# Attention scores evicted in halves of 128x512, each engine half of a pair, and the exponential of a_log four steps later

## The chip, the cores and the metric

The kernel runs on the 8 cores of one Trainium2 chip, without collectives. Each batch of 4 is computed by two cores, and each core writes one half of its batch's 1024 tokens. The metric is the device time of the slowest core in microseconds. A core has TensorE (PE, with weight loads shown as PEld), VectorE (DVE), ScalarE (ACT), GpSimd (POOL) and SyncE (SP), which run on their own and meet at semaphores.

## The reference, cut to what matters

A block of four layers: attention, experts, a state-space layer, experts again. Only attention is changed.

```python
x = x + attn(_layernorm(x, axis=-1), ...)      # changed here; x is [4, 1024, 128], H = 16 heads of 8
x = x + ffn(_layernorm(x, axis=-1), ...)
x = x + ssm(_layernorm(x, axis=-1), ...)       # uses A = -exp(A_log)
x = x + ffn(_layernorm(x, axis=-1), ...)

def kernel_func(q, k):
    scores = jnp.einsum('bhqd,bhkd->bhqk', q, k) / jnp.sqrt(HD)
    w = jax.nn.relu(scores)
    return w / (jnp.sum(w, axis=-1, keepdims=True) + 1e-6)
...
out = jnp.einsum('bhqk,bhkd->bhqd', kernel_func(q, k), v)
```

## The kernel before

Attention works in 64 steps, numbered m. A step is one half of the queries (512 of them), one group of four heads and one tile of 128 keys. Eight steps with the same queries and heads, and the eight key tiles, make a block.

In a step TensorE makes the scores of four heads: four matmuls of 32x512 (L451), one in each strip of 32 rows of its array. The outputs are 128 keys by 512 queries for each head. They go to a ring of three PSUM buffers of 128x1024 (`scores`, RING = 3). A buffer holds two heads and is called a pair, numbered u, so step m has the pairs 2m and 2m+1. ScalarE or VectorE then evicts the pair through relu and the scale into SBUF (`w`, a ring of six pairs, W_RING). These are the lines L285 on ScalarE and L367 on VectorE, 128x1024 each. At last TensorE multiplies the weights with the values (L465): four matmuls, one for each head, that add up in `psO` over the eight steps of a block. `v_in` holds a column of ones beside the values, so that the sum of the weights comes along.

TensorE's order is written out: scores of step m+1, then a task if the table `tasks` has one at m, then values of step m. The scores of a pair wait until the pair three before has been evicted (`wait_relu(pe, u - RING)`). The values wait for both pairs of their step. At the end of a block ScalarE copies `psO` to `oT` (L292), behind its relus of the next step, and the values of the next block wait for that copy. TensorE turns `oT` in a task, and VectorE divides (L376 to L382).

Who evicts which pair is a rule: ScalarE takes the even one and VectorE the odd one. In twelve steps, those that follow a stage of VectorE in the table `FIRST_CHUNK`, and two more, ScalarE takes both (`ACT_HAS_BOTH`):

```python
ACT_HAS_BOTH = {FIRST_CHUNK[stage] + 1 for stage in ON_DVE} | set(range(ACT_EXTRA - 1, STEPS // 2, ACT_EXTRA))
ON_ACT = [u % 2 == 0 or u // 2 in ACT_HAS_BOTH for u in range(PAIRS)]
```

`FIRST_CHUNK` places the first part of the experts' work among the steps from 36 on: the number is the step at which a stage runs. On TensorE these are tasks: turn_heads, project_heads, turn_xn, route, turn_parts. Those of VectorE are named in `ON_DVE`. ScalarE has heads_out, xn_out, tanh and parts_out.

ScalarE also makes `neg_a`, the exponential of `a_log` (L315), at step 32. It waits there until all weights of the state-space layer are loaded, which SyncE issues as its last transfers. GpSimd then multiplies `neg_a` by -1 and goes on to its stages of the experts.

Of the kernel before, what the change touches and what calls it, by code (L numbers as in the profile page):

```python
# [15 lines left out]
P = 128  # L16
TB = S // P
HALF = S // 2
# [40 lines left out]
class Tokens:  # L59
# [27 lines left out]
    def norm(self, dve, t, out, src):  # L87
# [7 lines left out]
RING = 3  # L95
# [3 lines left out]

FIRST_CHUNK = dict(turn_heads=36, heads_out=37, project_heads=38, out_sum=39, out_stats=41, out_scale=43,
                   in_stats=46, in_norm=49, turn_xn=50, xn_out=51, xn_low=51, route=52, compare=53, rank=55, take=57, tanh=58,
                   shares=59, turn_parts=60, parts_out=61)
ON_DVE = "out_sum", "out_stats", "out_scale", "in_stats", "in_norm", "xn_low", "compare", "rank", "take", "shares"

ACT_HAS_BOTH = {FIRST_CHUNK[stage] + 1 for stage in ON_DVE} | set(range(ACT_EXTRA - 1, STEPS // 2, ACT_EXTRA))
ON_ACT = [u % 2 == 0 or u // 2 in ACT_HAS_BOTH for u in range(PAIRS)]  # L110
PLACE = [sum(ON_ACT[v] == ON_ACT[u] for v in range(u)) for u in range(PAIRS)]

# [23 lines left out]
def attention(nc, k, a, ff):  # L138

    with ExitStack() as ctx:  # L140
# [35 lines left out]
        low_of = {"k": 0, "q": 1}  # L176
        v_place = (psO[:, :], scores[2][:, 0:HALF])

        def wait_relu(eng, u):
            eng.wait_ge(act_relu if ON_ACT[u] else dve_relu, PLACE[u] + 1)  # L180

        def wait_split(eng, which, g, half):

# [83 lines left out]
        @block.scalar  # L267
        def _(act):
            act.dma_start(k.ident[:, :], a["ident"]).then_inc(k.ident_loaded, 16)
            act.dma_start(k.minus_half[:, :], a["minus_half"]).then_inc(k.half_loaded, 16)  # L270
            for dst, name in ((w_qk["k"][:, :, :], "w_k"), (w_qk["q"][:, :, :], "w_q"), (w_v[:, :], "w_v")):
                act.dma_start(dst, a[name]).then_inc(weights_loaded, 16)

            def v_out(h):

                act.wait_ge(ones_set, 1)
                act.wait_ge(v_projected, h + 1)
                out = v_in[:, h * CT:(h + 1) * CT, 0:H * VW].rearrange("p t (h c) -> p t h c", c=VW)[:, :, :, 0:HD]
                act.copy(out, v_place[h].rearrange("p (t h d) -> p t h d", t=CT, d=HD)).then_inc(v_ready, 1)

            def relu(u):
                act.wait_ge(scored, u + 1)
                if u >= W_RING:
                    act.wait_ge(valued, (u - W_RING) // 2 + 1)
                act.activation(w[:, u % W_RING], scores[u % RING][:, :].rearrange("p (h q) -> p h q", h=2), ACT.Relu,  # L285
                               scale=SCALE).then_inc(act_relu, 1)

            def o_out(b):
                act.wait_ge(valued, (b + 1) * TB)
                if b >= 2:  # L290
                    act.wait_ge(o_turned, b - 1)
                act.copy(oT[:, b % 2], psO[:, :]).then_inc(o_copied, 1)  # L292

            for h in range(HALVES):
                act.wait_ge(xn_turned, h + 1)
                act.copy(xnT[:, halves[h]], scores[0][:, halves[h]]).then_inc(xnT_ready, 1)
            def compact_high(n):
                act.wait_ge(projected, len(FIRST) + n + 1)
                act.copy(two_terms[:, n, 0], psM[:, :]).then_inc(high_ready, 1)

            for n in range(len(FIRST)):
                act.wait_ge(projected, n + 1)
                act.copy(high[:, n], first_place[n]).then_inc(high_ready, 1)
            compact_high(0)
            v_out(0)
            v_out(1)
            for m in range(STEPS + 1):
                for u in (2 * m, 2 * m + 1):
                    if u < PAIRS and ON_ACT[u]:
                        relu(u)  # L310
                if m and m % TB == 0:
                    o_out(m // TB - 1)
                if m == STEPS // 2:
                    act.wait_ge(k.ssm_weights_loaded, k.ssm_weights_total)
                    act.activation(k.neg_a[:, :, :], k.a_log[:, :, :], ACT.Exp).then_inc(k.exp_a, 1)  # L315
                kind, *what = tasks.get(m - 1, ("",))
                if kind == "compact":
                    compact_high(COMPACT.index(tuple(what)))
                for stage in ff.act_stages:
                    if FIRST_CHUNK[stage] == m:  # L320
                        ff.act_stages[stage](act, 0)
                if m == STEPS - 3:
                    act.preload_act_table_set("silu_and_others")

        @block.vector
        def _(dve):
# [33 lines left out]
                split(n)  # L360
            compact_low(0)

            def relu(u):
                dve.wait_ge(scored, u + 1)
                if u >= W_RING:
                    dve.wait_ge(valued, (u - W_RING) // 2 + 1)
                dve.tensor_scalar(w[:, u % W_RING], scores[u % RING][:, :].rearrange("p (h q) -> p h q", h=2), SCALE, 0.0,  # L367
                                  ALU.mult, ALU.max).then_inc(dve_relu, 1)

            step = Chain(o_steps)  # L370
# [12 lines left out]
                                  ALU.mult).then_inc(o_done, 1)  # L383

            for m in range(STEPS + 1):
                for u in (2 * m, 2 * m + 1):
                    if u < PAIRS and not ON_ACT[u]:
                        relu(u)
                kind, *what = tasks.get(m - 1, ("",))
                if kind == "turn":  # L390
                    normalise(*what)
                if kind == "compact":
                    compact_low(COMPACT.index(tuple(what)))
                for stage in ff.dve_stages:
                    if FIRST_CHUNK[stage] == m:
                        ff.dve_stages[stage](dve, 0)
# [3 lines left out]
        def _(pe):  # L400
# [33 lines left out]
            def score(m):  # L434
# [3 lines left out]
                wait_split(pe, "k", g, kt // CT)  # L438
                for pair in range(2):
                    u = 2 * m + pair  # L440
                    if u >= RING:
                        wait_relu(pe, u - RING)
                    elif u == 0:
                        pe.wait_ge(xnT_ready, HALVES)
                    elif u == 1:
                        pe.wait_ge(first_split, len(FIRST))
                    else:
                        pe.wait_ge(v_ready, HALVES)
                    for j in range(2):
                        r = slice((2 * pair + j) * STRIP, (2 * pair + j + 1) * STRIP)  # L450
                        mm = pe.matmul(scores[u % RING][:, j * HALF:(j + 1) * HALF], qk["k"][r, g, kt * P:(kt + 1) * P],  # L451
                                       qk["q"][r, g, halves[half]], start=True, stop=True)
                    mm.then_inc(scored, 1)

            def values(m):

                g, kt, b = m // TB % GROUPS, m % TB, m // TB
                if kt == 0:
                    pe.wait_ge(v_ready, HALVES)
                    if b:  # L460
                        pe.wait_ge(o_copied, b)
                wait_relu(pe, 2 * m)
                wait_relu(pe, 2 * m + 1)
                for j in range(HG):
                    mm = pe.matmul(psO[j * STRIP:(j + 1) * STRIP, :], v_in[:, kt, (g * HG + j) * VW:(g * HG + j) * VW + STRIP], w[:, (2 * m + j // 2) % W_RING, j % 2],  # L465
                                   start=(kt == 0), stop=(kt == TB - 1))
                mm.then_inc(valued, 1)
# [1275 lines left out]
```

## Time and profile before

| what | us |
|---|---|
| median of 3 runs | 365.95 |
| lowest and highest run | 353.06, 375.09 |
| the profiled execution, its own time | 350.26 |
| its span (slowest core, core 0) | 348.5 |
| spans of the 8 cores | 343.3 to 348.5 |
| busy in the span: PE, DVE, ACT, POOL | 302.2, 232.0, 209.4, 149.3 |

The span runs from a core's first instruction to its last, and the rest of the time lies around it. Busy times of matmuls are modelled and overlap, so a busy TensorE is not one at its peak. The time line is the view that shows it: the distance from one start to the next is what a group of matmuls costs. Attention runs from 17 us to 137 us of the span.

### The profile page before, as it was taken

How to read it: one execution, taken by the hardware profiler on the slowest of the kernel's cores; microseconds unless marked ns; L12 is line 12 of the kernel's file. 1: busy time of each engine (PE TensorE's matmuls, PEld its weight loads, DVE VectorE, ACT ScalarE, POOL GpSimd, SP SyncE). 2: the span in 40 equal slices, each digit the busy share in tenths (PEclk: the TensorE clock that was granted, in tenths of full speed). 3: DMA queues.
4: the chain of work that ended last, by engine and by line, in shares of the span. 5: the costliest groups of instructions: out<-in, count | busy, mean ns of one | idle time of the engine just before them, and what ended most of it. 6: DMA issues, size and time to landing. Idle time of an engine off the chain costs nothing. (4 is left out here: it accounts for less than half of the span.)

```text
span 348.5 us, 4839 instructions; the slowest of 8 cores (343.3 to 348.5 us)
## 1 busy us (share of the span) xinstructions
PE 302.2 (87%) x1557; PEld 149.9 (43%) x1557; DVE 232.0 (67%) x432; ACT 209.4 (60%) x316; POOL 149.3 (43%) x122
## 2 busy tenths in 40 slices
PE   7999999979889987989988995976648999988993
PEld 3522223222332422756665552323225555455771
DVE  5378586756667555387963238875997997856552
ACT  1367667654678785343444364689859999401651
POOL 4000008972031000194448031896669897410652
PEclk9999999998999999899999996799677999999997
DMA  5043428340000000000000022032302332000001
GB/s 136 0 105 100 100 48 263 84 118 0 2 0 2 0 3 1 2 1 0 0 3 0 0 47 81 36 113 78 145 8 71 103 107 74 2 0 1 0 2 30
DMA packets 15754, 16.27 MB, mean 47 GB/s; under 512 B 4209, under 2 KB 9906, under 8 KB 15730
## 3 DMA queue, kind: packets, MB, share of 16 engines
q1 hardware_dynamic: 15010, 15.31, 15.9%
q10 hardware_dynamic: 720, 0.66, 0.8%
q8 instruction: 13, 0.21, 0.2%
q14 instruction: 11, 0.09, 0.1%
HBM read 11.90 MB, written 0.39 MB: 35 GB/s over the span
## 5 line engine op out<-in xcount | busy, mean ns | idle before, releaser
L285 ACT ACTIVATE att_w<-att_scores 128x1024 f32<-128x1024 f32 x76 | 75.5, 1025 | 30.6 <-PE att_scores L451 30.6
L367 DVE TENSOR_SCALAR att_w<-att_scores 128x1024 f32<-128x1024 f32 x52 | 63.7, 1225 | 35.7 <-PE att_scores L451 35.5
L809 POOL TENSOR_TENSOR ffn_hidden_low<-ffn_hidden,ffn_hidden_high 128x512 fp32r<-128x512 f32 x30 | 38.5, 1290 | 88.8 <-ACT ffn_hidden_high L830 88.7
L465 PE MATMUL att_psO<-att_w,att_v_in 128*32 128x512 f32 x512 | 69.3, 614 | 4.9 <-ACT att_oT L292 2.3
L451 PEld LDWEIGHTS att_scores<-att_q,att_k 32*128 32x128 f32 x256 | 17.5, 183 | 57.8 <-issue 53.8
L451 PE MATMUL att_scores<-att_q,att_k 32*128 32x512 f32 x256 | 38.8, 499 | 3.2 <-ACT att_w L285 2.8
L1332 POOL TENSOR_TENSOR ssm_part<-ssm_state,ssm_c_all 128x1024 f32<-128x1024 f32 x15 | 35.4, 2368 | 6.9 <-DVE ssm_state L1465 6.9
L865 DVE TENSOR_TENSOR ffn_silu<-ffn_silu,ffn_psC 128x512 f32<-128x512 f32 x24 | 16.4, 684 | 25.4 <-PE ffn_psC L918 23.4
L823 ACT ACTIVATE ffn_silu<-ffn_psP 128x512 f32<-128x512 f32 x30 | 18.0, 600 | 24.9 <-PE ffn_psP L690 24.9
L1184 POOL TENSOR_TENSOR ssm_feed<-ssm_dx,ssm_b_all 128x1024 f32<-128x1024 f32 x12 | 28.1, 2365 | 7.0 <-DVE ssm_feed L1451 4.3
L1598 PE MATMUL ssm_psX<-ssm_part,ident 128*128 128x512 f32 x60 | 31.0, 614 | 0.0
L830 ACT CAST ffn_hidden_high<-ffn_hidden 128x512 fp32r<-128x512 f32 x30 | 18.6, 619 | 10.8 <-DVE ffn_hidden L870 9.8
L870 DVE TENSOR_TENSOR ffn_hidden<-ffn_silu,ffn_psG 128x512 f32<-128x512 f32 x30 | 20.5, 686 | 6.0 <-PE ffn_psG L690 4.9
L1394 ACT ACTIVATE ssm_psD<-ssm_suffix,neg_a 128x512 f32<-128x512 f32 x32 | 20.4, 678 | 5.7 <-PEq L742 3.0
L1451 DVE SCALAR_TENSOR_TENSOR ssm_feed<-ssm_psD,ssm_feed 128x512 f32<-128x512 f32 x32 | 20.4, 686 | 4.9 <-ACT ssm_psD L1394 4.5
L1547 PEld LDWEIGHTS ssm_psX<-ident,ssm_scaled 128*128 128x128 f32 x104 | 13.5, 147 | 20.5 <-issue 11.2
L1403 ACT ACTIVATE ssm_scaled<-ssm_dx_turned,ssm_b_columns 128x256 f32<-128x256 f32 x52 | 22.0, 494 | 0.0
L1547 PE MATMUL ssm_psX<-ident,ssm_scaled 128*128 128x128 f32 x104 | 16.4, 285 | 6.0 <-ACT ssm_scaled L1403 6.0
L249 POOL TENSOR_TENSOR xn<-xn,b_out 128x1024 f32<-128x1024 f32 x1 | 2.4, 2377 | 43.5 <-DMA part_rows<-in_part_rows 43.5
L465 PEld LDWEIGHTS att_psO<-att_w,att_v_in 128*32 128x32 f32 x512 | 10.7, 109 | 22.2 <-issue 17.4
L690 PE MATMUL ffn_psP<-ffn_xnT_high,w_high 128*128 128x512 f32 x30 | 15.7, 524 | 4.5 <-DVE ffn_hidden L870 3.2
L1465 DVE TENSOR_TENSOR_SCAN ssm_state<-ssm_suffix,ssm_carry,ssm_psX 128x512 f32<-128x512 f32 x14 | 17.8, 1277 | 2.1 <-PE ssm_psX L1547 1.7
(243 smaller groups left out, 529.2 us busy)
## 6 DMA issues: line engine op xcount, KB each, us to landing
ssm_c_all<-bc_rows SPq DMA_DIRECT2D x16, 256.0 KB, 3.7
ssm_b_all<-bc_rows SPq DMA_DIRECT2D x12, 256.0 KB, 3.9
att_k<-att_two_terms SPq DMA_DIRECT2D x28, 64.0 KB, 2.1
att_q<-att_two_terms SPq DMA_DIRECT2D x28, 64.0 KB, 2.1
w<-in_fc SPq DMA_DIRECT2D x1, 1024.0 KB, 9.5
x<-in_x SPq DMA_DIRECT2D x2, 256.0 KB, 4.1
w<-in_fc SPq DMA_DIRECT2D x1, 512.0 KB, 5.8
conv_w<-in_conv_w SPq DMA_DIRECT2D x1, 512.0 KB
```

What stands on the lines that cost most here:

```text
L285: act.activation(w[:, u % W_RING], scores[u % RING][:, :].rearrange("p (h q) -> p h q", h=2), ACT.Relu, scale=SCALE).then_inc(act_relu, 1)
L367: dve.tensor_scalar(w[:, u % W_RING], scores[u % RING][:, :].rearrange("p (h q) -> p h q", h=2), SCALE, 0.0, ALU.mult, ALU.max).then_inc(d ...
L451: mm = pe.matmul(scores[u % RING][:, j * HALF:(j + 1) * HALF], qk["k"][r, g, kt * P:(kt + 1) * P], qk["q"][r, g, halves[half]], start=True ...
L465: mm = pe.matmul(psO[j * STRIP:(j + 1) * STRIP, :], v_in[:, kt, (g * HG + j) * VW:(g * HG + j) * VW + STRIP], w[:, (2 * m + j // 2) % W_RI ...
L809: pool.tensor_tensor(hidden_low[:, n % RING_H], hidden[:, n % RING_H], hidden_high[:, n % RING_H].bitcast(F32), ALU.subtract).then_inc(low ...
L870: dve.tensor_tensor(hidden[:, n % RING_H], silu[:, s % 2], psG[s % 2][:, :], ALU.mult).then_inc(hidden_ready, 1)
L1184: pool.tensor_tensor(self.feed[:, i % SSM_RING], self.dx[:, :, cols], b, ALU.mult).then_inc(self.pool_feed, 1)
L1332: pool.tensor_tensor(part_place(n), state[:, OWN_AT[n] % SSM_RING], c, ALU.mult).then_inc(pool_out, 1)
L1394: act.activation(out, span, ACT.Exp, scale=k.neg_a[:, e, n:n + 1]).then_inc(decay_ready, 1)
L1403: ins = act.mul(scaled[:, place % 2, t], dx_turned[:, t], b_columns[:, t, n:n + 1])
L1547: mm = pe.transpose(psF[e][:, t * P:(t + 1) * P], scaled[:, place % 2, t, e * P:(e + 1) * P], k.ident[:, :])
L1598: mm = pe.matmul(psY[e][:, :], k.ident[:, :], part_place(n)[:, e], start=False, stop=(n == MN - 1))
```

## The change

Scores are handed over matmul by matmul. A half, numbered q, is one head's 128x512; step m has the halves 4m to 4m+3. Each of the four score matmuls now waits for its own half of the buffer, and reports its own completion. The two relus work on 128x512, and the values wait head by head. Who evicts which half stands in a table: in an ordinary step ScalarE has the first half of each pair and VectorE the second. `HALVES_ON_ACT` names the steps in which ScalarE has one, three or four. Over all steps ScalarE has 151 halves and VectorE 105; before it was 76 and 52 pairs. The stages of `FIRST_CHUNK` move by up to two steps, and the exponential is made at step 36.

```diff
-FIRST_CHUNK = dict(turn_heads=36, heads_out=37, project_heads=38, out_sum=39, out_stats=41, out_scale=43,
-                   in_stats=46, in_norm=49, turn_xn=50, xn_out=51, xn_low=51, route=52, compare=53, rank=55, take=57, tanh=58,
+FIRST_CHUNK = dict(turn_heads=35, heads_out=37, project_heads=40, out_sum=41, out_stats=42, out_scale=43, in_stats=46,
+                   in_norm=49, turn_xn=50, xn_out=51, xn_low=51, route=52, compare=52, rank=54, take=57, tanh=57,
                    shares=59, turn_parts=60, parts_out=61)
-ACT_HAS_BOTH = {FIRST_CHUNK[stage] + 1 for stage in ON_DVE} | set(range(ACT_EXTRA - 1, STEPS // 2, ACT_EXTRA))
-ON_ACT = [u % 2 == 0 or u // 2 in ACT_HAS_BOTH for u in range(PAIRS)]
-PLACE = [sum(ON_ACT[v] == ON_ACT[u] for v in range(u)) for u in range(PAIRS)]
+HALF_SETS = {2: (True, False, True, False), 3: (True, False, True, True), 4: (True, True, True, True), 1: (False, False, True, False)}
+HALVES_ON_ACT = {2: 1, 4: 3, 9: 1, 13: 3, 14: 3, 16: 3, 22: 3, 27: 3, 31: 3, 32: 3, 36: 1, 38: 3, 40: 3, 41: 3, 42: 3,
+                 44: 4, 47: 4, 48: 3, 49: 3, 53: 4, 54: 3, 56: 3, 57: 3, 58: 3, 59: 3, 63: 3}
+ON_ACT = [on for m in range(STEPS) for on in HALF_SETS[HALVES_ON_ACT.get(m, 2)]]
+PLACE = [sum(ON_ACT[v] == ON_ACT[q] for v in range(q)) for q in range(2 * PAIRS)]
...
-            def relu(u):
-                act.wait_ge(scored, u + 1)
+            def relu(q):
+                u, j = divmod(q, 2)
+                act.wait_ge(scored, q + 1)
                 if u >= W_RING:
                     act.wait_ge(valued, (u - W_RING) // 2 + 1)
-                act.activation(w[:, u % W_RING], scores[u % RING][:, :].rearrange("p (h q) -> p h q", h=2), ACT.Relu,
-                               scale=SCALE).then_inc(act_relu, 1)
+                act.activation(w[:, u % W_RING, j], scores[u % RING][:, halves[j]], ACT.Relu, scale=SCALE).then_inc(act_relu, 1)
...
-                if m == STEPS // 2:
+                if m == STEPS // 2 + 4:
                     act.wait_ge(k.ssm_weights_loaded, k.ssm_weights_total)
...
                     for j in range(2):
+                        if u >= RING:
+                            wait_relu(pe, 2 * (u - RING) + j)
                         r = slice((2 * pair + j) * STRIP, (2 * pair + j + 1) * STRIP)
-                        mm = pe.matmul(scores[u % RING][:, j * HALF:(j + 1) * HALF], qk["k"][r, g, kt * P:(kt + 1) * P],
-                                       qk["q"][r, g, halves[half]], start=True, stop=True)
-                    mm.then_inc(scored, 1)
+                        pe.matmul(scores[u % RING][:, halves[j]], qk["k"][r, g, kt * P:(kt + 1) * P],
+                                  qk["q"][r, g, halves[half]], start=True, stop=True).then_inc(scored, 1)
...
-                wait_relu(pe, 2 * m)
-                wait_relu(pe, 2 * m + 1)
                 for j in range(HG):
+                    wait_relu(pe, 4 * m + j)
```

On TensorE, at the scores of step 7 (L451) and the values of step 6 (L465), the order with the semaphores that each matmul waits for was this:

```order
L451 MATMUL att_scores<-att_q,att_k 128x512 [waits att_dve_relu,att_strips_loaded0,att_first_split]
L451 MATMUL att_scores<-att_q,att_k 128x512
L451 MATMUL att_scores<-att_q,att_k 128x512 [waits att_act_relu]
L451 MATMUL att_scores<-att_q,att_k 128x512
L465 MATMUL att_psO<-att_w,att_v_in 32x512 [waits att_dve_relu,att_act_relu]
L465 MATMUL att_psO<-att_w,att_v_in 32x512 x3
```

The same place after the change, with the lines L455 and L467:

```order
L455 MATMUL att_scores<-att_q,att_k 128x512 [waits att_act_relu,att_strips_loaded0,att_first_split]
L455 MATMUL att_scores<-att_q,att_k 128x512 [waits att_dve_relu]
L455 MATMUL att_scores<-att_q,att_k 128x512 [waits att_act_relu]
L455 MATMUL att_scores<-att_q,att_k 128x512 [waits att_dve_relu]
L467 MATMUL att_psO<-att_w,att_v_in 32x512 [waits att_act_relu]
L467 MATMUL att_psO<-att_w,att_v_in 32x512 [waits att_dve_relu]
L467 MATMUL att_psO<-att_w,att_v_in 32x512 [waits att_act_relu]
L467 MATMUL att_psO<-att_w,att_v_in 32x512 [waits att_dve_relu]
```

Every one of the eight matmuls now waits for the half that it needs, where three did before.

On ScalarE, around the exponential, before the change (from the relu of step 31 on; the number in `scores` is the ring's buffer):

```order
L285 ACTIVATE att_w<-att_scores2 128x1024
L285 ACTIVATE att_w<-att_scores1 128x1024
L292 COPY att_oT<-att_psO 128x512
L315 ACTIVATE neg_a<-a_log 128x32
L285 ACTIVATE att_w<-att_scores0 128x1024
```

And after it (from the copy of step 32 on):

```order
L295 COPY att_oT<-att_psO 128x512
L289 ACTIVATE att_w<-att_scores0 128x512
L289 ACTIVATE att_w<-att_scores1 128x512
L289 ACTIVATE att_w<-att_scores2 128x512
L289 ACTIVATE att_w<-att_scores0 128x512
L289 ACTIVATE att_w<-att_scores1 128x512
L289 ACTIVATE att_w<-att_scores2 128x512
L289 ACTIVATE att_w<-att_scores1 128x512
L318 ACTIVATE neg_a<-a_log 128x32
```

The exponential stood right behind the copy at the end of block 3; seven relus of steps 33 to 36 now lie between the two.

On VectorE, at the stages out_sum (`ffn1_y`), out_stats and out_scale (`ffn1_yn`), before the change (steps 39 to 43):

```order
L601 TENSOR_TENSOR ffn1_y<-att_psM,xn 128x512
L367 TENSOR_SCALAR att_w<-att_scores2 128x1024
L73 BN_STATS ffn1_out_stats<-ffn1_y 128x6 x4
L76 BN_AGGR ffn1_out_moments<-ffn1_out_stats 128x2 x4
L79 TENSOR_SCALAR ffn1_out_var_eps<-ffn1_out_moments 128x4
L367 TENSOR_SCALAR att_w<-att_scores0 128x1024
L613 SCALAR_TENSOR_TENSOR ffn1_yn<-ffn1_y,ffn1_out_moments,gamma 128x128 x4
```

And after it (steps 41 to 43):

```order
L603 TENSOR_TENSOR ffn1_y<-att_psM,xn 128x512
L371 TENSOR_SCALAR att_w<-att_scores0 128x512
L73 BN_STATS ffn1_out_stats<-ffn1_y 128x6 x4
L76 BN_AGGR ffn1_out_moments<-ffn1_out_stats 128x2 x4
L79 TENSOR_SCALAR ffn1_out_var_eps<-ffn1_out_moments 128x4
L371 TENSOR_SCALAR att_w<-att_scores2 128x512
L371 TENSOR_SCALAR att_w<-att_scores0 128x512
L615 SCALAR_TENSOR_TENSOR ffn1_yn<-ffn1_y,ffn1_out_moments,gamma 128x128 x4
```

Before, VectorE had no eviction in step 42, behind the statistics. Now the statistics run in step 42, and the two halves of step 43 stand right behind them.

## Rows read from the trace of the kernel before

**Rows 1.** The page's head: the span and the range of the cores.

```profile
span 348.5 us, 4839 instructions; the slowest of 8 cores (343.3 to 348.5 us)
```

**Rows 2.** Stretch, length, busy us (instructions): PE, PEld, DVE, ACT, POOL; clock, DMA share, GB/s.

```profile
20.00:137.00 117.00, 109.59 (x826) 34.59 (x824) 78.39 (x119) 81.43 (x90) 28.70 (x34) 0.99 0.23 59
```

**Rows 3.** Time line, ordinary steps: start, length, engine, line, operation, [idle before it <-releaser].

```profile
49.35 0.51 PE L451 MATMUL att_scores<-att_q,att_k 32*128 32x512 f32 x4
...
49.79 1.06 PE L465 MATMUL att_psO<-att_w,att_v_in 128*32 128x512 f32 x8
49.89 1.02 ACT L285 ACTIVATE att_w<-att_scores 128x1024 f32<-128x1024 f32 x1 [0.71 <-PE att_scores L451]
49.94 1.22 DVE L367 TENSOR_SCALAR att_w<-att_scores 128x1024 f32<-128x1024 f32 x1 [0.45 <-PE att_scores L451]
...
50.79 0.68 PE L451 MATMUL att_scores<-att_q,att_k 32*128 32x512 f32 x4
...
51.40 1.07 PE L465 MATMUL att_psO<-att_w,att_v_in 128*32 128x512 f32 x8
...
52.39 0.51 PE L451 MATMUL att_scores<-att_q,att_k 32*128 32x512 f32 x4
```

**Rows 4.** Time line, step 42, where ScalarE has both pairs.

```profile
94.94 2.85 ACT L285 ACTIVATE att_w<-att_scores 128x1024 f32<-128x1024 f32 x3 [0.71 <-PE att_scores L451]
...
95.83 0.69 PE L451 MATMUL att_scores<-att_q,att_k 32*128 32x512 f32 x4
...
97.03 1.07 PE L465 MATMUL att_psO<-att_w,att_v_in 128*32 128x512 f32 x8 [0.50 <-ACT att_w L285]
```

**Rows 5.** Time line, TensorE and then ScalarE, at the boundary of step 24.

```profile
60.54 0.64 PE L451 MATMUL att_scores<-att_q,att_k 32*128 32x512 f32 x4
61.35 1.07 PE L465 MATMUL att_psO<-att_w,att_v_in 128*32 128x512 f32 x8 [0.17 <-ACT att_oT L292]
...
60.66 0.59 ACT L292 COPY att_oT<-att_psO 128x512 f32<-128x512 f32 x1
61.15 1.03 ACT L285 ACTIVATE att_w<-att_scores 128x1024 f32<-128x1024 f32 x1
```

**Rows 6.** Time line of TensorE, then ScalarE, then a stretch, at the exponential.

```profile
77.58 0.49 PE L451 MATMUL att_scores<-att_q,att_k 32*128 32x512 f32 x2 [1.78 <-ACT att_w L285]
78.01 0.66 PE L472 MATMUL att_psM<-ident,att_oT 128*128 128x128 f32 x4
78.59 1.94 PE L465 MATMUL att_psO<-att_w,att_v_in 128*32 128x512 f32 x8
...
82.58 0.51 PE L451 MATMUL att_scores<-att_q,att_k 32*128 32x512 f32 x4
...
76.39 0.23 ACT L315 ACTIVATE neg_a<-a_log 128x32 f32<-128x32 f32 x1 [2.18 <-DMA keep<-in_keep]
...
78.50:82.50 4.00, 4.00 (x22) 0.69 (x20) 2.63 (x5) 1.02 (x1) 1.95 (x5) 0.57 0.00 0
```

**Rows 7.** Time line: the last steps on core 0, then core 3's exponential and last steps.

```profile
134.20 0.50 PE L451 MATMUL att_scores<-att_q,att_k 32*128 32x512 f32 x2 [0.72 <-ACT att_w L285]
...
135.22 1.96 PE L465 MATMUL att_psO<-att_w,att_v_in 128*32 128x512 f32 x16
...
73.80 0.23 ACT L315 ACTIVATE neg_a<-a_log 128x32 f32<-128x32 f32 x1 [0.26 <-DMA keep<-in_keep]
...
131.08 1.96 PE L465 MATMUL att_psO<-att_w,att_v_in 128*32 128x512 f32 x16
```

**Rows 8.** Time line of VectorE: 128x512 with an operand in PSUM, in the experts.

```profile
160.41 0.69 DVE L630 TENSOR_TENSOR ffn_xnT_low<-ffn_psX,ffn_xnT_high 128x512 fp32r<-128x512 f32 x1
161.02 0.68 DVE L865 TENSOR_TENSOR ffn_silu<-ffn_silu,ffn_psC 128x512 f32<-128x512 f32 x1
```

**Rows 9.** Time line of VectorE: the statistics of out_stats.

```profile
93.65 0.86 DVE L73 BATCH_NORM_STATS2 ffn_out_stats<-ffn_y 128x6 f32<-128x128 f32 x4
```

More of the change, by code:

```diff
@@ L177, in attention, with wait_relu @@
         v_place = (psO[:, :], scores[2][:, 0:HALF])
-        def wait_relu(eng, u):
-            eng.wait_ge(act_relu if ON_ACT[u] else dve_relu, PLACE[u] + 1)
+        def wait_relu(eng, q):
+            eng.wait_ge(act_relu if ON_ACT[q] else dve_relu, PLACE[q] + 1)
         def wait_split(eng, which, g, half):
@@ L307, in _ @@
             for m in range(STEPS + 1):
-                for u in (2 * m, 2 * m + 1):
-                    if u < PAIRS and ON_ACT[u]:
-                        relu(u)
+                for q in range(4 * m, 4 * m + 4):
+                    if q < 2 * PAIRS and ON_ACT[q]:
+                        relu(q)
                 if m and m % TB == 0:
                     o_out(m // TB - 1)
-                if m == STEPS // 2:
+                if m == STEPS // 2 + 4:
                     act.wait_ge(k.ssm_weights_loaded, k.ssm_weights_total)
@@ L361, in _, with relu @@
             compact_low(0)
-            def relu(u):
-                dve.wait_ge(scored, u + 1)
+            def relu(q):
+                u, j = divmod(q, 2)
+                dve.wait_ge(scored, q + 1)
                 if u >= W_RING:
                     dve.wait_ge(valued, (u - W_RING) // 2 + 1)
-                dve.tensor_scalar(w[:, u % W_RING], scores[u % RING][:, :].rearrange("p (h q) -> p h q", h=2), SCALE, 0.0,
+                dve.tensor_scalar(w[:, u % W_RING, j], scores[u % RING][:, halves[j]], SCALE, 0.0,
                                   ALU.mult, ALU.max).then_inc(dve_relu, 1)
@@ L385, in _ @@
             for m in range(STEPS + 1):
-                for u in (2 * m, 2 * m + 1):
-                    if u < PAIRS and not ON_ACT[u]:
-                        relu(u)
+                for q in range(4 * m, 4 * m + 4):
+                    if q < 2 * PAIRS and not ON_ACT[q]:
+                        relu(q)
                 kind, *what = tasks.get(m - 1, ("",))
@@ L440, in score @@
                     u = 2 * m + pair
-                    if u >= RING:
-                        wait_relu(pe, u - RING)
-                    elif u == 0:
+                    if u == 0:
                         pe.wait_ge(xnT_ready, HALVES)
@@ L446, in score @@
                         pe.wait_ge(first_split, len(FIRST))
-                    else:
+                    elif u < RING:
                         pe.wait_ge(v_ready, HALVES)
                     for j in range(2):
+                        if u >= RING:
+                            wait_relu(pe, 2 * (u - RING) + j)
                         r = slice((2 * pair + j) * STRIP, (2 * pair + j + 1) * STRIP)
-                        mm = pe.matmul(scores[u % RING][:, j * HALF:(j + 1) * HALF], qk["k"][r, g, kt * P:(kt + 1) * P],
-                                       qk["q"][r, g, halves[half]], start=True, stop=True)
-                    mm.then_inc(scored, 1)
+                        pe.matmul(scores[u % RING][:, halves[j]], qk["k"][r, g, kt * P:(kt + 1) * P],
+                                  qk["q"][r, g, halves[half]], start=True, stop=True).then_inc(scored, 1)
             def values(m):
```

## Prediction

> **What bounds the kernel now.** I read the page first, then the attention stretch in the time line of TensorE, ScalarE and VectorE, then the same places on other cores. The span is 348.5 us, the slowest of cores that range from 343.3 [rows 1]. The change lies in attention. There, from 20 to 137 us, TensorE is busy 109.6 of 117 us, VectorE 78.4 and ScalarE 81.4 [rows 2]. TensorE sets the pace, but it is not dense. Call S(m) the four score matmuls of step m and V(m) its value matmuls. TensorE runs S(m+1), sometimes a task, then V(m). Undisturbed, S lasts 49.79 - 49.35 = 0.44 and V lasts 50.79 - 49.79 = 1.00, so a step could take 1.43. It takes 1.44 and 1.60 in turn (S starts at 49.35, 50.79, 52.39) [rows 3]. Those tenths, and larger holes at some steps, are what the change can win.
>
> A step's end follows two rules. V(m) starts at S(m+1)+0.44+T, where T is a task, or at S(m)+D, where D is the time until the weights of step m are there and TensorE has reacted. The later one counts. If x is the time from S(m) to S(m+1), the next one is x' = max(1.43+T, D+1.00-x). A late step so makes the next one cheap, and a task (a turn takes 78.59 - 78.01 = 0.58 or more, this one partly at the lower clock [rows 6]) hides a late D.
>
> **The parts of the change.** (1) *Ordinary steps.* Now VectorE starts its pair 0.59 after S (49.94 - 49.35), works 1.22, and V starts at 51.40, so D = 51.40 - 49.35 = 2.05 [rows 3]. Then x' = 3.05 - x: 1.43 and 1.61 alternate, mean 1.52, which is what the rows show. After the change VectorE takes two halves. The trace has no relu of 128x512; the nearest are VectorE instructions of 128x512 on PSUM that last 0.68 to 0.69 and follow each other after 161.02 - 160.41 = 0.61 [rows 8]. TensorE's reaction to one attached wait I take as 0.06: ScalarE ends at 49.89+1.02 = 50.91 and the second pair of scores starts at 50.79+0.68-0.51 = 50.96. The other end is 0.15: in [rows 4] three evictions take 2.85, so the first two end at 94.94 + (2.85-1.02)/2 + 1.02 = 96.88, and V starts at 97.03. There V has a separate wait ahead of its first matmul; in the new order each of the four has one attached, hence 0.06. So D = 0.59+0.61+0.69+0.06 = 1.95, x' = 2.95 - x, the mean of 1.43 and 1.52 is 1.475. I put 38 steps in this class (64, less seven block boundaries and some 19 after tasks or unequal shares): 38 x 0.045 = 1.7 us. With a reaction of 0.15 it is 38 x 0 = 0. Fewer ordinary steps also come in a run (a late neighbour gives the excess back), which is worth up to 38 x 0.025 = 1 us more. **I take 2.4, range 0 to 3.4.** The ring of three PSUM buffers no longer holds the second pair: its halves are free at 0.59+0.69+0.06 = 1.34, before the next S.
>
> (2) *Steps where ScalarE has more.* Now twelve steps give both pairs to ScalarE. Such a V starts 97.03 - 95.83 = 1.20 after S [rows 4], 0.76 more than 0.44; it shows in full at steps 11, 42, 44 and 58 (4 x 0.76 = 3.0), more at boundaries (below), and not where a task or late step covers it. After the change twenty steps have three halves on ScalarE and three steps have four. ScalarE's copy of 128x512 lasts 0.59 and the next instruction starts 61.15 - 60.66 = 0.49 after it [rows 5]. D is 0.54+0.98+0.59+0.06 = 2.17 for three halves, 2.66 for four; x' after a 1.43 is 1.74 and 2.23. Uncovered threes are steps 4, 13, 27, 31, 38, 42, 58: 7 x 0.3 = 2.1. The fours at 44, 47, 53 follow late steps or a task and cost about 0.3, 0.2, 0. Step 43 keeps two halves on VectorE behind the statistics of out_stats: their first part lasts 0.86 [rows 9], and with its sequels they start at 1.3 after S(42), so VectorE comes free some 1.2 after S(43) and costs about 0.5. Sum 3.1 against 3.0. **Gain 0, range -2 to +1.**
>
> (3) *Block boundaries* (m = 8, 16, ... 56). V waits for the copy of psO, which waits for the V before: V starts 61.35 - 60.54 = 0.81 after S, 0.37 over [rows 5]. This stays. Now five cost 0.38 and two, with both pairs on ScalarE, some 1.2: together 4.3. After, five boundaries have three halves. The copy stands behind them, so ScalarE begins it at 0.54+3x0.49 = 2.01, and D = 2.01+0.59+0.10 = 2.70, x' up to 2.27 (0.84 over). Two plain ones 0.8, 16 and 32 at 0.84, 40 covered by the projection task, 48 and 56 about 0.7: 3.9. **Gain 0.4.** At step 63 TensorE waits 0.72 for ScalarE behind its table load [rows 7]; a half is shorter by 1.02-0.59 = 0.43. **Gain 0.4.**
>
> (4) *Exponential of a_log.* ScalarE waits 2.18 us for the last weight transfer and runs it at 76.39; two relus stand behind it, and TensorE loses 1.78 us. Then the granted clock is 0.57 on average between 78.5 and 82.5, most of it at 1.2 GHz, where TensorE had just stood idle. From 78.01 to 82.58 a turn, V, S and V take 4.57; at full clock 0.58+1.00+0.44+1.00 = 3.02, so 1.55 is lost [rows 6]. Sum 3.3. It can be read in another way too: core 3, whose wait is short (0.26), ends attention at 131.08+1.96, core 0 at 135.22+1.96: 4.1 earlier, and those cores are the ones near 343.3 [rows 1, 7]. Four steps later is 4 x 1.47 plus a turn and a heads transpose, 7 us: about 80 us against a transfer landing at 76.4. SyncE does not wait for attention at that point, so the landing stays. Behind the exponential, GpSimd scales the result and prepares parts; its first stage of the experts is needed at step 42, some 10 us later, so 7 us of delay costs nothing there. If that cover were gone it would cost up to 7 us on GpSimd, not on TensorE. **I take 3.7, between the two readings; range 0** (if a core without the wait is as slow) **to 4.1.**
>
> (5) *What is only longer.* 151 halves x 0.49 on ScalarE is 74 us, 105 x 0.61 on VectorE is 64; neither comes near the 117. Moved stages of the first chunk (projection two steps later, others by one) keep their work; I cost them at nothing because a task on TensorE adds the same T wherever it stands, and up to 0.5 if a stage is late.
>
> Sum: 2.4 + 0 + 0.4 + 0.4 + 3.7 = 6.9. All of it comes through: what follows attention takes 348.5 - 137.2 = 211.3 on core 0 and 343.3 - 133.0 = 210.3 on core 3 [rows 1, 7], whenever attention ends. The profiled execution took 350.26, its span and 1.8 us around it: 350.3 - 6.9 = **343.4 us**.
>
> *A rule against the change.* When the four scores start together, ScalarE starts at +0.54 for the first pair and VectorE at +0.59 for the second [rows 3]: one more increment costs about 0.05 at most, and the second halves stand behind the first anyway, so the rows say nothing is lost. The Trainium skill (TensorE: Matmul & The Clock Gate, The cost: per-tile semaphore tail) says that increments by concurrent matmuls serialize at about 26 ns each and advises one on the last. An estimate from that page would put the fourth half 0.08 later than the first.
>
> **The rivals.** *The halves give nothing* (0.30): VectorE's second half is late by 0.1, by a reaction of 0.15 or a longer pitch, and only part 4 remains. For it: VectorE has less room per step than ScalarE. Against: 0.61 and 0.06 come from rows. 350.3 - 3.7 = 346.6. *Serial handover* (0.06): every score matmul reports one at a time and the last reports 0.15 later (3 x 0.05). D grows by 0.15, x by 0.075, x 38 = 2.9: 343.4 + 2.9 = 346.3. The rule above is this rival. *The change does not remove the wait* (0.04): the transfer lands after the new place too; 343.4 + 3.7 = 347.1. *Slower* (0.08): the added waits, five more per step net of those merged, each cost TensorE's queue time and pull the four value matmuls apart. For it: all four start together now with one wait. Against: the third score matmul has an attached wait and still starts within the 0.51 of the four [rows 3]. At 0.045 us each, 64 x 5 x 0.045 = 14.4 us: 343.4 + 14.4 = 357.8. It decides from 6.9/320 = 0.022 us per wait on (no gain left).
>
> **How the numbers follow.** The forecast, attention 5 to 11 us shorter, has 0.52; its own range is 339.5 to 345.5. The measurement tells about 2%, 7 us, from no change. The forecast sits on that border: 0.45 of chance for faster (most of its half above 7, nearly none of the rivals), 0.08 slower, 0.47 within. The runs shown lie above the profiled execution: median 365.95, lowest 353.06. If the changed kernel's runs lie as far up as the median, 343.4 becomes 359; I keep the profiled scale for the value and let the range reach there. Low end: parts at their best, 3.4+1+0.8+4.1 = 9.3, and 3 more for late steps that a neighbour covers after all: 338. High end 359.
>
> **What would show it.** Right: in ordinary stretches S to S of 1.43 to 1.52; no TensorE wait near 75 us and a granted clock of 1.00 from 72 to 90 us; last V near 129.5 on core 0; relus of 0.59 and 0.69. Wrong: S lasting over 0.5 with nothing awaited (waits cost queue time), VectorE halves more than 0.65 apart, boundaries over 1.3, a new clock drop, or a tail other than 210 to 212 us.

## The result, and the profile after

The changed kernel's profiled execution took 341.74 us where that of before took 350.26. Timed in turn on one chip, the change is at 0.967 of the time of before [0.9628, 0.9711]; a second run of it gave 341.27 us against 353.76, ratio 0.9659 [0.9617, 0.9701]. (Some executions, whatever the kernel, have cores that run some per cent longer at a lower clock; they are left out, and where only such were had, the whole time is given as unmeasured.) The forecast was 343.4 us within 338 to 359, a ratio of 0.980: the direction was right and the size too small.

The page's head after, beside [rows 1], and two groups of its costliest instructions (busy us, mean ns of one, then the idle time before them):

```profile
span 339.8 us, 5026 instructions; the slowest of 8 cores (337.3 to 339.8 us)
...
L289 ACT ACTIVATE att_w<-att_scores 128x512 f32<-128x512 f32 x151 | 79.8, 606 | 22.0 <-PE att_scores L455 21.6
L371 DVE TENSOR_SCALAR att_w<-att_scores 128x512 f32<-128x512 f32 x105 | 68.3, 687 | 21.7 <-PE att_scores L455 19.4
```

The cores are now within 2.5 us of each other, where they were 5.2 apart. The halves last 0.606 and 0.687 us, as taken (0.59 and 0.69). The stretches of core 0, beside [rows 2] (columns as there):

```profile
20.00:129.00 109.00, 104.57 (x825) 31.21 (x818) 81.78 (x169) 85.10 (x164) 28.77 (x34) 1.00 0.24 63
72.00:90.00 18.00, 17.36 (x143) 5.78 (x144) 13.42 (x29) 13.79 (x29) 4.52 (x8) 1.00 0.02 3
```

Attention fits in 109 us where it needed 117, and in the stretch that held the wait the granted clock stays at 1.00. Ordinary steps on core 0, TensorE first and then ScalarE and VectorE, beside [rows 3] (S and V are the score and the value matmuls of a step):

```profile
50.88 0.51 PE L455 MATMUL att_scores<-att_q,att_k 32*128 32x512 f32 x4
51.32 1.07 PE L467 MATMUL att_psO<-att_w,att_v_in 128*32 128x512 f32 x8
...
52.31 0.51 PE L455 MATMUL att_scores<-att_q,att_k 32*128 32x512 f32 x4
52.75 1.08 PE L467 MATMUL att_psO<-att_w,att_v_in 128*32 128x512 f32 x8
...
53.77 0.50 PE L455 MATMUL att_scores<-att_q,att_k 32*128 32x512 f32 x4
...
51.41 1.08 ACT L289 ACTIVATE att_w<-att_scores 128x512 f32<-128x512 f32 x2 [0.37 <-PE att_scores L455]
...
51.45 2.72 DVE L371 TENSOR_SCALAR att_w<-att_scores 128x512 f32<-128x512 f32 x4 [0.17 <-PE att_scores L455]
```

S to S is now 1.43 and 1.46 in turn. V starts 0.44 after S each time, so its first matmul is never late; in every second step its last one is, by 0.03 in the matmul records. It waits for VectorE's second half. S lasts 0.51 with four waits as with two. The boundaries of steps 16 and 24, beside [rows 5]:

```profile
45.74 0.50 PE L455 MATMUL att_scores<-att_q,att_k 32*128 32x512 f32 x4
46.99 1.06 PE L467 MATMUL att_psO<-att_w,att_v_in 128*32 128x512 f32 x8 [0.75 <-issue]
47.99 0.51 PE L455 MATMUL att_scores<-att_q,att_k 32*128 32x512 f32 x4
...
58.65 0.51 PE L455 MATMUL att_scores<-att_q,att_k 32*128 32x512 f32 x4
59.47 1.06 PE L467 MATMUL att_psO<-att_w,att_v_in 128*32 128x512 f32 x8 [0.31 <-issue]
60.47 0.51 PE L455 MATMUL att_scores<-att_q,att_k 32*128 32x512 f32 x4
```

With three halves on ScalarE (step 16) V starts 1.25 after S and S to S is 2.25; with two (step 24) 0.82 and 1.82. The exponential and the last steps, beside [rows 6, 7]:

```profile
78.18 0.22 ACT L318 ACTIVATE neg_a<-a_log 128x32 f32<-128x32 f32 x1
...
124.24 0.50 PE L455 MATMUL att_scores<-att_q,att_k 32*128 32x512 f32 x2
125.11 0.50 PE L455 MATMUL att_scores<-att_q,att_k 32*128 32x512 f32 x2 [0.37 <-ACT att_w L289]
125.54 0.66 PE L474 MATMUL att_psM<-ident,att_oT 128*128 128x128 f32 x4
126.12 1.99 PE L467 MATMUL att_psO<-att_w,att_v_in 128*32 128x512 f32 x16
```

The exponential waits for nothing, on this core and on the seven others (77.7 to 79.1 us). At step 63 the wait is 0.37 where it was 0.72, and the last values start 9.1 us earlier than at 135.22. Of these 9.1, 8.1 are attention; the rest is that this execution began attention earlier.

The best measure of attention is the time from the first value matmul to the last, as nothing of loading or of the tail is in it. In us by core, 0 to 7, from start to start, counted from the matmul records ("on all" means within 0.1):

| kernel | first to last value matmul |
|---|---|
| before | 116.1 113.5 116.8 112.7 115.7 113.9 115.8 113.5 |
| only the exponential moved | 112.3 on all |
| halves and exponential, tables of before | 110.5 on all |
| the change | 108.0 on all |
| two halves at the boundaries too | 106.4 on all |
| fewer steps with three halves | 105.5 on seven, 106.1 on one |

### The profile page after: what moved, and what is told of

Same layout as the page of the kernel before. It is cut to its first block and busy times, and to the rows that moved or that the text cites. A ratio compares the mean times of both kernels' runs of the same rounds, so it can differ in the third digit from the quotient of the medians.

```text
span 339.8 us, 5026 instructions; the slowest of 8 cores (337.3 to 339.8 us)
## 1 busy us (share of the span) xinstructions
PE 296.7 (87%) x1557; PEld 145.5 (43%) x1557; DVE 236.0 (69%) x485; ACT 213.1 (63%) x391; POOL 149.4 (44%) x122
## 5 line engine op out<-in xcount | busy, mean ns | idle before, releaser
L289 ACT ACTIVATE att_w<-att_scores 128x512 f32<-128x512 f32 x151 | 79.8, 606 | 22.0 <-PE att_scores L455 21.6
L371 DVE TENSOR_SCALAR att_w<-att_scores 128x512 f32<-128x512 f32 x105 | 68.3, 687 | 21.7 <-PE att_scores L455 19.4
L467 PE MATMUL att_psO<-att_w,att_v_in 128*32 128x512 f32 x512 | 70.7, 604 | 3.3 <-issue 3.3
L455 PEld LDWEIGHTS att_scores<-att_q,att_k 32*128 32x128 f32 x256 | 13.0, 181 | 53.7 <-issue 52.7
L455 PE MATMUL att_scores<-att_q,att_k 32*128 32x512 f32 x256 | 33.6, 495 | 0.8 <-ACT att_v_in L282 0.4
L467 PEld LDWEIGHTS att_psO<-att_w,att_v_in 128*32 128x32 f32 x512 | 11.9, 108 | 21.1 <-issue 12.1
```

Of the source, the lines that this page charges most:

```text
L289: act.activation(w[:, u % W_RING, j], scores[u % RING][:, halves[j]], ACT.Relu, scale=SCALE).then_inc(act_relu, 1)
L371: dve.tensor_scalar(w[:, u % W_RING, j], scores[u % RING][:, halves[j]], SCALE, 0.0, ALU.mult, ALU.max).then_inc(dve_relu, 1)
L455: pe.matmul(scores[u % RING][:, halves[j]], qk["k"][r, g, kt * P:(kt + 1) * P], qk["q"][r, g, halves[half]], start=True, stop=True).then_i ...
```

## Experiments: the exponential

**Its move alone.** The kernel before, with one line changed:

```diff
-                if m == STEPS // 2:
+                if m == STEPS // 2 + 4:
```

> The kernel before with one edit: the exponential of a_log at step 36 instead of 32; pairs and tables as before. Theory (the wait of ScalarE and the clock drop behind it are a part of their own, worth 3.7 us, and the halves are worth the rest): no TensorE wait near 75 us, granted clock 1.00 from 72 to 90 us, from the first to the last value matmul 112.5 us on every core (116.1 on core 0 of before, 112.7 on its core 3), span near 344.5, ratio 0.985 to 0.99. Rival (the slow cores are slow for another reason): span above 346.5, ratio above 0.995.

It took 347.6 and 347.9 us, the kernel before on the same chip 352.2 to 353.7: some 5 us less. Core 0 and core 3 of this kernel, ScalarE's time line:

```profile
79.95 0.22 ACT L315 ACTIVATE neg_a<-a_log 128x32 f32<-128x32 f32 x1
...
80.01 0.22 ACT L315 ACTIVATE neg_a<-a_log 128x32 f32<-128x32 f32 x1
```

There is no wait, and all eight cores have the same 112.3 us. On core 0 that is 116.1 - 112.3 = 3.8 us of attention, almost what I took (3.7). On core 3, whose wait had been 0.26, it is 0.4. The profiled executions are only 350.26 - 347.91 = 2.4 apart.

**The change with the exponential put back.**

```diff
-                if m == STEPS // 2 + 4:
+                if m == STEPS // 2:
```

> The changed kernel with one edit undone: the exponential at step 32 again. Theory: attention now comes to step 32 earlier than before (value matmuls of step 32 at 72.6 instead of 74.3 us) while the transfer still lands between 73.8 and 77.2, so the wait is 1 to 4 us long, the clock falls again on the cores with a wait over about 1.7 us, and the span is 343 to 346 against 339.8. Rival (a faster eviction covers the wait): span under 341.5.

It ran at 347.35 and 348.11 us, 6 us over the change's 341.0 to 341.8. Its cores took from 337.3 to 345.4 us. ScalarE and the stretch of the lost time, core 7:

```profile
77.46 0.23 ACT L318 ACTIVATE neg_a<-a_log 128x32 f32<-128x32 f32 x1 [4.05 <-DMA keep<-in_keep]
...
72.00:90.00 18.00, 14.04 (x96) 4.19 (x92) 9.55 (x18) 9.13 (x19) 6.69 (x10) 0.81 0.19 39
```

And ScalarE on core 1:

```profile
72.52 0.26 ACT L318 ACTIVATE neg_a<-a_log 128x32 f32<-128x32 f32 x1
```

Waits by core 0 to 7: 3.78, none, 1.87, 3.49, 3.43, 1.11, 3.37, 4.05. Attention: 113.0, 108.0, 109.6, 113.3, 112.6, 108.8, 112.5, 113.7. Two things follow. A kernel with faster attention reaches the exponential earlier while the transfer lands when it did, so the same line costs more: at most 2.9 us of wait before, 4.05 here. And the kernel's time is that of its slowest core, so it takes the longest of eight waits, while core 1 is as fast as in the change.

The clock belongs to it. From 72 to 90 us the mean granted clock is 1.00 on cores 1, 5 and 2 (no wait, 1.11, 1.87), 0.91 on 6, 4 and 0 (3.37, 3.43, 3.78), and 0.81 on 3 and 7 (3.49, 4.05). In the kernel before, cores 4, 6, 0 and 2 (1.83 to 2.91) show 0.91 and the others (0.26 to 1.42) show 1.00. A wait of about 1.85 is thus found on both sides.

## Experiments: the halves and the tables

**The change with the tables of before.** The stages of `FIRST_CHUNK` as before, and four halves on ScalarE in just the twelve steps that gave it both pairs:

```diff
-HALVES_ON_ACT = {2: 1, 4: 3, 9: 1, 13: 3, 14: 3, 16: 3, 22: 3, 27: 3, 31: 3, 32: 3, 36: 1, 38: 3, 40: 3, 41: 3, 42: 3,
-                 44: 4, 47: 4, 48: 3, 49: 3, 53: 4, 54: 3, 56: 3, 57: 3, 58: 3, 59: 3, 63: 3}
+HALVES_ON_ACT = {m: 4 for m in {FIRST_CHUNK[stage] + 1 for stage in ON_DVE} | set(range(ACT_EXTRA - 1, STEPS // 2, ACT_EXTRA))}
```

> The changed kernel with the old rule and the old stage table: ordinary steps two halves each, the twelve steps in which ScalarE had both pairs give it all four halves, FIRST_CHUNK as before; exponential at step 36. Theory (sharing every pair shortens ordinary steps; the table only trims): steps S to S of 1.43 to 1.46 in ordinary stretches, fours at 11, 42, 44, 58 at 2.2, boundaries 40 and 56 at about 2.7, in all 1.5 us over the changed kernel, span 341 to 342. Rival (the gain comes from the tuned table): ordinary steps 1.5 and more, span 343 or more.

344.13 and 344.30 us, 110.5 us of attention. So the halves are worth 112.3 - 110.5 = 1.8 us, and the tables 2.5, of which I had expected 1.5. Step 40 shows what the tables do: the boundary with all four halves on ScalarE, on core 3,

```profile
85.06 0.74 PE L454 MATMUL att_scores<-att_q,att_k 32*128 32x512 f32 x4
86.81 1.07 PE L466 MATMUL att_psO<-att_w,att_v_in 128*32 128x512 f32 x8 [1.01 <-issue]
87.81 0.50 PE L454 MATMUL att_scores<-att_q,att_k 32*128 32x512 f32 x4
```

costs 2.75, and the projection task stands at another step (2.53 there). In the change it stands at this boundary and covers the wait: 1.72 and 2.52 for the same two steps, 1.0 us less. The cover is worth 0.8 of it (a boundary with three halves costs 2.25 uncovered, an ordinary step 1.43) and one half fewer on ScalarE 0.5 (2.25 for 2.75); the third half at step 38 takes 0.3 back. The sums of S to S on core 3, from the matmul records:

| stretch | halves alone | tables |
|---|---|---|
| first V to step 34 | -1.6 | +0.8 |
| steps 35 to 41 | -0.2 | -1.0 |
| steps 42 to 62 | +0.3 | -2.3 |
| end | -0.3 | -0.1 |

Most of what the tables give lies from step 42 on, where fours became threes or twos: steps 42 and 58 now cost 0.25 over an ordinary step where each cost 0.76, and the fours behind the tasks of steps 50, 52 and 54, which cost 0.23 each, are gone.

**Two halves at the boundaries.** Steps 16, 32, 40, 48 and 56 taken out of the table of threes.

```diff
-HALVES_ON_ACT = {2: 1, 4: 3, 9: 1, 13: 3, 14: 3, 16: 3, 22: 3, 27: 3, 31: 3, 32: 3, 36: 1, 38: 3, 40: 3, 41: 3, 42: 3,
-                 44: 4, 47: 4, 48: 3, 49: 3, 53: 4, 54: 3, 56: 3, 57: 3, 58: 3, 59: 3, 63: 3}
+HALVES_ON_ACT = {2: 1, 4: 3, 9: 1, 13: 3, 14: 3, 22: 3, 27: 3, 31: 3, 36: 1, 38: 3, 41: 3, 42: 3,
+                 44: 4, 47: 4, 49: 3, 53: 4, 54: 3, 57: 3, 58: 3, 59: 3, 63: 3}
```

> The changed kernel with two halves on ScalarE instead of three at the block boundaries 16, 32, 40, 48 and 56. Theory (the copy of psO stands behind the third half on ScalarE): the step after 16, 32 and 56 falls from 2.25 to 1.82, after 48 by less, together 1.5 us, span about 338.3. Rival (VectorE needs the relief there, because it divides the block before): VectorE's second half is late, the steps stay above 2.1, no gain.

Step 16 on core 3:

```profile
45.98 0.50 PE L455 MATMUL att_scores<-att_q,att_k 32*128 32x512 f32 x4
46.81 1.06 PE L467 MATMUL att_psO<-att_w,att_v_in 128*32 128x512 f32 x8 [0.32 <-issue]
47.80 0.51 PE L455 MATMUL att_scores<-att_q,att_k 32*128 32x512 f32 x4
```

S to S is 1.82 where it was 2.25, and attention takes 106.4 us, 1.6 less. Its whole time stays unmeasured; the four cores at full clock took 336.0 to 339.0 us, those of the change 337.3 to 339.8.

**One report per pair.** Both relus of a pair wait for the pair's last score matmul, as before the change.

```diff
-                act.wait_ge(scored, q + 1)
+                act.wait_ge(scored, u + 1)
...
-                        pe.matmul(scores[u % RING][:, halves[j]], qk["k"][r, g, kt * P:(kt + 1) * P],
-                                  qk["q"][r, g, halves[half]], start=True, stop=True).then_inc(scored, 1)
+                        mm = pe.matmul(scores[u % RING][:, halves[j]], qk["k"][r, g, kt * P:(kt + 1) * P],
+                                       qk["q"][r, g, halves[half]], start=True, stop=True)
+                    mm.then_inc(scored, 1)
```

(VectorE's wait likewise.)

> The changed kernel, but scores are reported once for each pair, by its second matmul, as before; evictions and waits of TensorE stay in halves. Theory (the four score matmuls run side by side and end within 0.03 us, so reporting each one brings nothing; what helps is that each engine evicts half of a pair): first to last value matmul 108.0 us within 0.3. Rival 1 (the handover of each half brings the gain): 109.5 or more. Rival 2 (increments of matmuls that run side by side serialize and delay): 107.5 or less.

341.44 us in a single execution, 108.0 or 108.1 us of attention on every core, as with the change. Ordinary steps on core 3:

```profile
50.52 0.51 PE L455 MATMUL att_scores<-att_q,att_k 32*128 32x512 f32 x4
50.96 1.06 PE L468 MATMUL att_psO<-att_w,att_v_in 128*32 128x512 f32 x8
51.96 0.51 PE L455 MATMUL att_scores<-att_q,att_k 32*128 32x512 f32 x4
52.39 1.07 PE L468 MATMUL att_psO<-att_w,att_v_in 128*32 128x512 f32 x8
53.39 0.51 PE L455 MATMUL att_scores<-att_q,att_k 32*128 32x512 f32 x4
```

S to S is 1.44 and 1.43, where the change alternates between 1.43 and 1.46. The report per matmul costs some 0.02 in every second step, and nothing that the sum of attention shows. The four start together, so the handover in halves gives no earlier start either: VectorE's first half starts 0.54 after S here and 0.57 in the change (51.45 - 50.88). The Trainium skill (TensorE: Matmul & The Clock Gate, The cost: per-tile semaphore tail) says that the increments of concurrent matmuls come one after the other, and advises one on the last. The 0.02 to 0.03 point its way, and the time is untouched.

**All four waits ahead of the values.**

```diff
                 for j in range(HG):
                     wait_relu(pe, 4 * m + j)
+                for j in range(HG):
```

> The changed kernel, but the four waits of the value matmuls stand together ahead of the first of the four. Theory (a wait attached to the matmul reacts in 0.06 us, one ahead of it in 0.15 us, and only the fourth matmul has to wait for VectorE's second half): D rises by 0.09 and more in each ordinary step, so the step after a 1.43 is 1.52 to 1.58 instead of 1.45; in all first to last value matmul 109.5 to 110.5 us. Rival (the waits' place does not matter): 108.0 within 0.3.

Core 3:

```profile
49.48 0.51 PE L455 MATMUL att_scores<-att_q,att_k 32*128 32x512 f32 x4
50.05 1.07 PE L468 MATMUL att_psO<-att_w,att_v_in 128*32 128x512 f32 x8
51.04 0.51 PE L455 MATMUL att_scores<-att_q,att_k 32*128 32x512 f32 x4
51.48 1.06 PE L468 MATMUL att_psO<-att_w,att_v_in 128*32 128x512 f32 x8
52.48 0.51 PE L455 MATMUL att_scores<-att_q,att_k 32*128 32x512 f32 x4
```

V now starts 0.57 after S in every second step, because its first matmul waits for VectorE's second half, and it starts 0.15 after that half ends (49.90); in the change the fourth matmul alone waits for it and starts 0.06 after its end (52.79 for 52.73, core 0). S to S is 1.56 and 1.44, and attention takes 109.7 us: 1.7 more, about the whole worth of the halves. Its whole time stays unmeasured too.

**A whole pair to each engine.** Still halves of 128x512, but in ordinary steps ScalarE has both halves of the first pair and VectorE both of the second:

```diff
-HALF_SETS = {2: (True, False, True, False), 3: (True, False, True, True), 4: (True, True, True, True), 1: (False, False, True, False)}
+HALF_SETS = {2: (True, True, False, False), 3: (True, False, True, True), 4: (True, True, True, True), 1: (False, False, True, False)}
```

> The changed kernel, but in the ordinary steps (33 of 64) ScalarE takes both halves of the first pair and VectorE both of the second, still 128x512 each. Theory: D stays near 1.95, but the ring is now late: the fourth score matmul waits for ScalarE's second half, free 0.54+0.49+0.59+0.06 = 1.68 after S against 1.43, so it starts 0.2 late in every other ordinary step and attention grows by 33/2 x 0.2 = 3 us to 111. Rival (only the size of an eviction matters, not which engine has which): 108.0 within 0.5.

110.8 us of attention on six cores and 112.3 on cores 3 and 5. The single execution took 346.93 us, and these two are its slowest cores: from 113 to 116 us their granted clock is 0.56, where the other six have 1.00 and run the same work. What set it off is not known: TensorE was busy from 108 to 113 us, with the 12 short matmuls (128x8) of the route task among its work. So 110.8 is the figure to compare. Ordinary steps of core 3, long before that stretch:

```profile
49.89 0.51 PE L455 MATMUL att_scores<-att_q,att_k 32*128 32x512 f32 x4
50.33 1.07 PE L467 MATMUL att_psO<-att_w,att_v_in 128*32 128x512 f32 x8
51.32 0.73 PE L455 MATMUL att_scores<-att_q,att_k 32*128 32x512 f32 x4
51.98 1.07 PE L467 MATMUL att_psO<-att_w,att_v_in 128*32 128x512 f32 x8
52.98 0.51 PE L455 MATMUL att_scores<-att_q,att_k 32*128 32x512 f32 x4
```

Every second S lasts 0.73: its fourth matmul waits for ScalarE's second half of the step before, which ends at 51.51, and starts at 51.56 (matmul records), as I had expected. V stands behind it in TensorE's order and so follows 0.66 after S. S to S is 1.43 and 1.66, worse than with undivided pairs (1.43 and 1.61). So cutting the relus brings nothing by itself. What brings the gain is that both engines work on each buffer at once, so that no score matmul waits for the ring.

**Fewer steps with three halves.** Steps 4, 13, 16, 27, 31, 32, 38, 40, 48 and 56 get two halves; VectorE takes ten more.

```diff
-HALVES_ON_ACT = {2: 1, 4: 3, 9: 1, 13: 3, 14: 3, 16: 3, 22: 3, 27: 3, 31: 3, 32: 3, 36: 1, 38: 3, 40: 3, 41: 3, 42: 3,
-                 44: 4, 47: 4, 48: 3, 49: 3, 53: 4, 54: 3, 56: 3, 57: 3, 58: 3, 59: 3, 63: 3}
+HALVES_ON_ACT = {2: 1, 9: 1, 14: 3, 22: 3, 36: 1, 41: 3, 42: 3,
+                 44: 4, 47: 4, 49: 3, 53: 4, 54: 3, 57: 3, 58: 3, 59: 3, 63: 3}
```

> The changed kernel with two halves on ScalarE instead of three at the five boundaries and also at steps 4, 13, 27, 31 and 38. Theory (x' = max(1.43+T, D+1.00-x) with D = 1.95 for two and 2.17 for three): each of 4, 13, 27 and 38 gives back about 0.25 us, 31 nothing, on top of the 1.6 us of the boundaries: first to last value matmul 105.4 us, span about 337, ratio to the kernel before about 0.96. Rival (VectorE needs relief at those steps): 106.4 or more.

339.29 us (339.18 to 339.39), ratio to before 0.9601 [0.9552, 0.965], where the change on the same chip gave 341.27. Each of its four executions lies below each of the change's four (340.95 to 341.83). Attention takes 105.5 us: at four uncovered steps a third half had cost 0.25 each, and at a boundary up to 0.43, as S to S shows there (1.45 for 1.71; 1.82 for 2.25). The one core with 106.1 (core 4) waits 0.61 us at the scores of step 32 for a transfer of `att_q`. And the exponential, reached at 76.1 to 78.3 us, waits again on two cores, 0.05 and 0.69 us, here without cost to TensorE: with attention faster still, four steps are barely enough. The change itself was run again beside it:

> The changed kernel once more, beside its variants on one chip: first to last value matmul 108.0 us on every core, span 337 to 340, ratio 0.965 to 0.975.

**Both together** (fewer threes, one report per pair):

> The kernel with fewer threes and, besides, one report for each pair of scores. Reporting by pairs made ordinary steps 1.43 throughout instead of 1.43 and 1.45, and left the sum at 108.0. Theory: first to last value matmul 105.2 to 105.5 us, the time that of the kernel with fewer threes within 0.3 us. Rival (half as many reports free ScalarE and VectorE sooner once the threes are gone): under 104.9.

105.3 us of attention, 0.2 less than with fewer threes alone. Its whole time stays unmeasured.

## Why the prediction came out as it did

**What bounds the kernel, and the rule x' = max(1.43+T, D+1.00-x).** TensorE sets the pace, and the rule held. It gave the boundaries (2.27 and 1.82 forecast, 2.25 and 1.82 measured) and the uncovered threes (1.74 forecast, 1.68 to 1.72 measured). What stood behind D in the ordinary steps of before was read wrongly, as the next paragraph says.

**(1) Ordinary steps.** The prediction put the late V down to VectorE's pair (D = 2.05). But VectorE is done at 49.94 + 1.22 = 51.16, 0.24 before V starts at 51.40, and TensorE needs some 0.15 for a wait that stands ahead of V. What is late in [rows 3] is the third score matmul. It starts at 50.97 in the matmul records, 0.18 behind the first, which is why S lasts 0.68 there: it waits for the ring, for ScalarE's whole pair of the step before, which ends at 49.89 + 1.02 = 50.91. V stands 0.43 behind it. The prediction mentions this wait of the ring but prices the gain by VectorE alone. With the ring's wait gone and VectorE's pair as it was, V could have started at about 51.16 + 0.15 = 51.31 (an estimate), so both parts count, and that the number came near is in part luck.

Forecast 2.4. The halves alone gave 1.8 from the first V to the last, and that includes 0.3 at the end that I had counted in part 3, so 1.5 remain. Two more numbers were off and partly offset each other. S to S fell from a mean of 1.52 to 1.44, not to 1.475, since only V's fourth matmul is late and it runs beside the others. And the class has some 20 steps, not 38: after step 34 nearly every step has a task or an unequal share, and the table of stretches shows the halves giving 1.6 before it and nothing after it.

**(2) Unequal shares.** Forecast 0, and this is the term that was mis-sized: measured it is some 1.8 of the 2.5 that the tables gave. I set twelve fours of before against twenty threes and three fours, and found 3.0 and 3.1. With the tables of before, the fours at 11, 42, 44 and 58 do cost 0.76 each, but I had left out the one at 60 (0.43 over its task: 2.19 for 1.76) and those behind the tasks at 50, 52 and 54 (0.23 each), in all about 4.1. With the new tables six threes cost 0.26 each, where I had seven at 0.3 (the one at 31 shows no cost), and steps 43 and 44 some 0.75, in all about 2.3.

**(3) Boundaries and end.** The prices were right (above). The tables gave some 0.65 at the boundaries, forecast 0.4. The wait at step 63 fell by 0.35, forecast 0.4.

**(4) The exponential.** On core 0 it gave 3.8 for 3.7. On the profiled execution the whole sum is therefore 3.8 + 1.8 + 2.5 = 8.1 in attention (116.1 - 108.0), and 350.26 - 341.74 = 8.5 with what lies around it, against 6.9. But the timed gain is larger, 353.1 or 353.6 to 341.7, and the reason is the base. Among eight cores the longest wait counts, it differs from core to core (0.26 to 2.91 in one execution), and the profiled execution was a short one at 350.26. Others of before took 351.1 to 354.5; those of the change lie within 0.9 us of one another, on two chips. "I keep the profiled scale for the value" is thus the step that fell short by 3 us. In the executions of before that took 351.1 to 354.5 the slowest core took 349.3 to 352.7 and the fastest 342.6 to 345.3, where [rows 1] has 348.5 and 343.3: it is mainly the slow ones that are slower. That it is the wait which makes them so is an inference: the scatter vanishes with the wait, but those executions have no trace.

**(5) Moved stages.** Part 5 says that a task adds the same wherever it stands. That is true of the task and not of the wait that it covers, 0.8 at step 40; part 3 had counted this cover, so it is no part of the shortfall.

**The rivals.** *The halves give nothing* falls: 1.8 us. *Serial handover* falls with the run of one report per pair, which is no faster. *The change does not remove the wait* falls on all eight cores. *Slower* falls: the four value matmuls start within 0.04 of each other though each has its own wait, and the opposite is true, since waits put together ahead of them cost 1.7 us more.

**Tail.** Forecast 210 to 212 us after attention. Counted as there, to the end of the last value matmul, it is 209.7 to 211.3 in the kernel before and 209.1 to 211.7 in the change, so the range was a little narrow. With only the exponential moved it is 210.4 to 212.8, which is one reason why that kernel's cores (343.0 to 346.1) are no faster than the quick cores of before. What sets those 1 to 2 us was not tried.

## What to carry to other kernels

Where two engines empty the buffers that a third one fills, give each of them a part of every buffer: the ring then frees evenly, which cutting the work finer does not do by itself. Put the unequal shares and the tasks so that one's wait lies under the other's work, and price a moved task by what it covers, not by its length. An engine on the critical path should not wait for a transfer whose landing differs from core to core: the kernel pays the longest of eight, one profile may show a short one, and the cost grows as the work ahead of it gets faster.

## What was not expected of the hardware

A wait attached to the matmul that needs it costs less than the same waits standing ahead of the first one: the matmul starts 0.06 instead of 0.15 after the eviction ends, the other three need not wait for it, and V starts 0.44 instead of 0.57 after S in every second step, 1.7 us over attention. A semaphore increment on each of four concurrent matmuls is nearly free here: 108.0 us with and without. And an idle TensorE cost more than its idle time: with waits of 4.05 and 3.78 the granted clock from 72 to 90 us was 0.81 and 0.91, and attention was 5.7 and 5.0 us longer than without. An idle TensorE is not the only thing that goes before such a fall: two cores of the run with whole pairs had 0.56 from 113 to 116 us with no wait ahead of it.
